# Layers 1 and 3 project queries, keys and values from both partition halves, and split later images inside unrolled softmax loops

### What is the reference?

```python
def _L1_conv_ref(x, gamma, beta, w_qkv, b_qkv, scale, w_out, b_out):
    h = group_norm(x.reshape(B, N, C), gamma, beta)      # 32 groups of 2 channels, eps 1e-3
    q, v, k = jnp.split(h @ w_qkv + b_qkv, 3, axis=-1)
    attn = jax.nn.softmax(scale * jnp.einsum('bnc,bmc->bnm', q, k), axis=-1)
    h = jnp.einsum('bnm,bmc->bnc', attn, v) @ w_out + b_out
    return h.reshape(B, H, W, C) + x

def _L3_attn_ref(E, WQ, WK, WV):                         # E = layer norm of the tokens
    Q, K, V = (jnp.einsum('bsd,ed->bse', E, W) for W in (WQ, WK, WV))
    W = jnp.einsum('bqd,bkd->bqk', Q, K) / sqrt(D)
    M = jnp.where(W == 0, 0, tril)
    x_exp = jnp.exp(W - jnp.max(W, -1, keepdims=True)) * M
    A = x_exp / (jnp.sum(x_exp, -1, keepdims=True) + 1e-9)
    return jnp.einsum('bqk,bkd->bqd', A, V)
```

### Which lines change?

xT now holds 128 partitions x 2048 tokens: partitions 0 to 63 hold the first half of each image, 64 to 127 the second half, with the weights loaded into both halves. The projections are as many matmuls as before, in pairs that take their operands from one partition half and then the other. ScalarE's copies and normalization of xT and the group statistics work on 128 partitions; the statistics of the halves are joined with one more small matmul. Image 0's queries and keys are projected ahead of V, image 1's behind it; images 2 and 3 in quarters (one matmul each) inside the blocks of images 0 and 1. The splits of images 1 to 3 stand between VectorE's and ScalarE's softmax operations, and each image's scores wait for its own parts alone. The loops are written out for all four images. The folding of layer 2's W1 moves into the loop of layer 1, and GpSimd's weight splits go between its copies of keys.

```diff
-        xT = ebuf[0:C, 0:B, :].rearrange("p k l -> p (k l)")
+        xT = ebuf[:, 0:2, :].rearrange("p k l -> p (k l)")
...
-            def attention(f, steps):
+            def attention(f, aside):
 
                 lo, hi = slice(0, C), slice(C, P)
-                for b in range(B):
+
+                def raw_in(b, keys_only):
+
+                    return f * RAWS + (b + 1 if b < 2 else 2 + QUARTERS * (b - 2) + (2 if keys_only else QUARTERS))
+
+                def key_parts(b):
                     h, cols = b % 2, slice(b * L, (b + 1) * L)
-
-                    dve.wait_ge(S["qk_raw"], f * B + b + 1)
+                    dve.wait_ge(S["qk_raw"], raw_in(b, True))
+                    if b >= 2:
+
+                        dve.wait_ge(S["qk2_part"], f * B + b - 1)
                     nc.vector.tensor_copy(k_parts[:, 0, cols], k_raw[:, h, :]).then_inc(S["k1_part"], 1)
                     dve.wait_ge(S["k1_part"], f * B + b + 1)
                     nc.vector.tensor_tensor(k_rest[:, h, :], k_raw[:, h, :], k_parts[:, 0, cols], ALU.subtract)
+
+                def query_parts(b):
+                    h, cols = b % 2, slice(b * L, (b + 1) * L)
+                    dve.wait_ge(S["qk_raw"], raw_in(b, False))
                     nc.vector.tensor_copy(q_parts[0][:, cols], q_raw[:, h, :]).then_inc(S["q1_part"], 1)
                     dve.wait_ge(S["q1_part"], f * B + b + 1)
                     nc.vector.tensor_copy(q_parts[1][lo, cols], q_parts[0][lo, cols])
                     nc.vector.tensor_tensor(q_rest[hi, h, :], q_raw[hi, h, :], q_parts[0][hi, cols], ALU.subtract).then_inc(S["qk_rest"], 1)
-                    if b:
-                        third_parts(f, b - 1)
-                third_parts(f, B - 1)
+
+                def third_parts(b):
+                    h, cols = b % 2, slice(b * L, (b + 1) * L)
+                    dve.wait_ge(S["qk2_part"], f * B + b + 1)
+                    nc.vector.tensor_tensor(q_parts[1][hi, cols], q_rest[hi, h, :], q_parts[0][hi, cols], ALU.subtract)
+                    nc.vector.tensor_tensor(k_parts[lo, 2, cols], k_rest[lo, h, :], k_parts[lo, 1, cols], ALU.subtract).then_inc(S["qk3_part"], 1)
 
...
+                        if more and i == 1 and b:
+                            key_parts(b + 1)
+                        if more and i == 2:
+                            query_parts(b + 1)
+                        if more and i == 4:
+                            third_parts(b + 1)
+                        if i == 5:
+                            aside(b)
...
-                nonlocal link
-                base = link_base[0] + n_link[0]
+                key_parts(0)
+                query_parts(0)
+                key_parts(1)
+                third_parts(0)
+                if not f:
+
+                    dve.wait_ge(S["layer1_pe"], LAYER1_PE["bias"])
+                    nc.vector.tensor_tensor(b1_2[:], ps[:, 0, 0:H2C], b1_2[:], ALU.add).then_inc(S["layer1_dve"], 1)
                 row_max(0, 0)
-                with dve.Fori(0, B - 1) as b:
-                    n_link[0] = 0
-                    link = link_in(b * steps + base)
-                    image(b, True)
-                    assert n_link[0] == steps, n_link[0]
-                n_link[0] = 0
-                link = link_in((B - 1) * steps + base)
-                image(B - 1, False)
-                n_link[0], link_base[0] = 0, base + B * steps
-                link = link_in(link_base[0])
-
-            def third_parts(f, b):
-
-                lo, hi = slice(0, C), slice(C, P)
-                h, cols = b % 2, slice(b * L, (b + 1) * L)
-                dve.wait_ge(S["qk2_part"], f * B + b + 1)
-                nc.vector.tensor_tensor(q_parts[1][hi, cols], q_rest[hi, h, :], q_parts[0][hi, cols], ALU.subtract)
-                nc.vector.tensor_tensor(k_parts[lo, 2, cols], k_rest[lo, h, :], k_parts[lo, 1, cols], ALU.subtract).then_inc(S["qk3_part"], 1)
+                for b in range(B):
+                    image(b, b + 1 < B)
...
+            def fold_experts(b):
+
+                if b:
+                    return
+                for e in range(E):
+                    last = nc.vector.tensor_scalar(W1_2[:, e * H2:(e + 1) * H2], W1_2[:, e * H2:(e + 1) * H2],
+                                                   ln_g2[:, e:e + 1], None, ALU.mult)
+                last.then_inc(S["layer1_dve"], 1)
+
+            attention(0, fold_experts)
...
-            attention(0)
-            for q in range(5):
-                split_weights(q)
+            for b, splits in enumerate(((), (0,), (1, 2), (3, 4))):
+                copy_keys(0, b)
+                for q in splits:
+                    split_weights(q)
...
-                    last = nc.scalar.activation(vS[:, h * 2 * T:(h + 1) * 2 * T, :], banks(4 + 2 * h).rearrange("p (t c) -> p t c", c=C), ACT.Copy)
+                    last = nc.scalar.activation(vS.rearrange("p (b h t) c -> p h b (t c)", b=B, h=2)[:, h], banks(4 + 2 * h).rearrange("p (b f) -> p b f", b=B), ACT.Copy)
                 last.then_inc(S["v_ready"], 1)
-                for b in range(B):
-                    h = b % 2
-                    act.wait_ge(S["qk_mm"], f * B + b + 1)
-                    if b >= 2:
-
-                        act.wait_ge(S["qk_rest"], f * B + b - 1)
+
+                def raw(dst, src, keys):
                     if f:
-                        nc.scalar.activation(q_raw[:, h, :], banks(4 * h), ACT.Copy, scale=C ** -0.5)
-                        nc.scalar.activation(k_raw[:, h, :], banks(4 * h + 2), ACT.Copy).then_inc(S["qk_raw"], 1)
-                    else:
-                        nc.scalar.activation(q_raw[:, h, :], banks(4 * h), ACT.Identity, bias=bq1[:], scale=scale1[:])
-                        nc.scalar.activation(k_raw[:, h, :], banks(4 * h + 2), ACT.Identity, bias=bk1[:]).then_inc(S["qk_raw"], 1)
-                    if b:
-                        second_parts(f, b - 1)
-                second_parts(f, B - 1)
+                        return nc.scalar.activation(dst, src, ACT.Copy, scale=1.0 if keys else C ** -0.5)
+                    if keys:
+                        return nc.scalar.activation(dst, src, ACT.Identity, bias=bk1[:])
+                    return nc.scalar.activation(dst, src, ACT.Identity, bias=bq1[:], scale=scale1[:])
+
+                def raw_quarter(b, j):
+
+                    act.wait_ge(S["qk_mm"], f * RAWS + 2 + QUARTERS * (b - 2) + j + 1)
+                    act.wait_ge(S["qk_rest"], f * B + b - 1)
+                    dst = (k_raw, q_raw)[j // 2][:, b % 2, j % 2 * HALF:(j % 2 + 1) * HALF]
+                    raw(dst, ps[:, 0, :], j < 2).then_inc(S["qk_raw"], 1)
+
+                def second_parts(b):
+
+                    h, cols = b % 2, slice(b * L, (b + 1) * L)
+                    act.wait_ge(S["qk_rest"], f * B + b + 1)
+                    nc.scalar.activation(k_parts[:, 1, cols], k_rest[:, h, :], ACT.Copy)
+                    nc.scalar.activation(q_parts[0][C:P, cols], q_rest[C:P, h, :], ACT.Copy).then_inc(S["qk2_part"], 1)
+
+                for b in range(2):
+                    act.wait_ge(S["qk_mm"], f * RAWS + b + 1)
+                    raw(k_raw[:, b, :], banks(4 * b + 2), True)
+                    raw(q_raw[:, b, :], banks(4 * b), False).then_inc(S["qk_raw"], 1)
+                second_parts(0)
...
+                        if b + 2 < B and i < QUARTERS:
+                            raw_quarter(b + 2, i)
+                        if more and i == 3:
+                            second_parts(b + 1)
...
-                with act.Fori(0, B - 1) as b:
-                    image(b, True)
-                image(B - 1, False)
-
...
+            def transpose_halves(x, done, ready=None, n=0):
+
+                for b in range(B):
+                    if ready and b % 2 == 0:
+                        pe.wait_ge(S[ready], n + b // 2 + 1)
+                    for h in range(2):
+                        for t in range(BT):
+                            last = mm(ps[h * C:(h + 1) * C, 4 + b, t * P:(t + 1) * P], x[:, b * T + h * BT + t, :], ident[:], start=True, stop=True)
+                    last.then_inc(S[done], 1)
+
             def carry(bank, at=0):
 
                 mm(ps[:, bank, at:at + 1], ident[:], ident[:, 0:1], start=True, stop=True)
 
             def attention(f):
                 w_qk, w_v = (w_qk3, WV3) if f else (w_qk1, w_vo)
+                def project(k, b, h, bank):
+
+                    half = slice(h * C, (h + 1) * C)
+                    return mm(ps[:, bank, :], w_qk[half, k, :], xT[half, b * HALF:(b + 1) * HALF], start=True, stop=True)
+
+                def project_image(b):
+                    for k in (1, 0):
+                        for h in range(2):
+                            last = project(k, b, h, 4 * b + 2 * k + h)
+                    last.then_inc(S["qk_mm"], 1)
+
+                def project_quarter(b, j):
+
+                    pe.wait_ge(S["qk_raw"], f * RAWS + 2 + QUARTERS * (b - 2) + j)
```

(125 more changed lines are left out.)

47 lines of the change are left out of this document (20 added, 27 removed).

### What does the profiler show before the change?

One profiled execution on the slowest core, in us unless ns is written; L12 is line 12 of the kernel. 1 busy time (PEld: TensorE's weight loads), 2 busy tenths in 40 slices (PEclk: granted clock), 3 DMA queues, 4 the chain that ended last, 5 costly groups with the idle time before them and its releaser, 6 DMA issues.

```text
span 2276.5 us, 22718 instructions
## 1 busy us (share of the span) xinstructions
PE 1735.8 (76%) x7933; PEld 922.1 (41%) x7933; DVE 1493.8 (66%) x1750; ACT 894.0 (39%) x1155; POOL 1177.7 (52%) x657
## 2 busy tenths in 40 slices
PE   4887778878788888776996693399977961099996
PEld 2332223223223322253785362222444650077774
DVE  6889988898989889966445747822248774033333
ACT  3546645564555464323332100355423221033442
POOL 3888978898889888933510116200000004746553
PEclk7988998898889898875998555599957975599998
DMA  6565655665565555591310001100000000166666
GB/s 169 188 202 191 210 176 178 206 207 196 183 210 201 175 198 192 197 277 48 110 57 1 0 0 34 55 0 0 0 0 1 0 1 21 48 243 234 238 228 164
DMA packets 126070, 286.82 MB, mean 126 GB/s; under 512 B 41145, under 2 KB 73594, under 8 KB 120810
## 3 DMA queue, kind: packets, MB, share of 16 engines
q1 hardware_dynamic: 113018, 221.84, 29.9%
q0 software_dynamic: 12032, 63.37, 8.0%
q10 hardware_dynamic: 928, 0.44, 0.1%
HBM read 251.15 MB, written 36.01 MB: 126 GB/s over the span
## 4 chain that ended last, share of the span: by engine, by line
PE 48%; DVE 26%; POOL 9%; issue 9%; ACT 5%; DMA 2%; SPq 0%; DVEq 0%; POOLq 0%; ACTq 0%
PE ps L1522 14%; PE ps L1955 7%; DVE xs L622 4%; PE ps L1881 4%; POOL gbuf L1123 4%; DVE gbuf L622 4%; PE ps L1746 3%; PE ps L1968 3%; PE ps L1899 3%; DVE ps L605 3%; POOL slot_rows L1195 3%; PE ps L1715 2%; POOL ebuf L1116 2%; PE ps L1732 1%; DVE rowmax L718 1%
## 5 line engine op out<-in xcount | busy, mean ns | idle before, releaser
L1522 PE MATMUL ps<-gbuf,ident 128*128 128x512 f32 x1024 | 533.0, 658 | 0.0
L1123 POOL TENSOR_TENSOR gbuf<-xs,c_sb 128x1024 f32<-128x1024 f32 x128 | 300.5, 2353 | 68.5 <-DVE xs L622 68.2
L1123 POOL TENSOR_TENSOR gbuf<-gbuf,c_sb 128x1024 f32<-128x1024 f32 x128 | 300.0, 2352 | 60.2 <-DVE gbuf L622 55.0
L1522 PEld LDWEIGHTS ps<-gbuf,ident 128*128 128x128 f32 x1024 | 199.9, 206 | 271.2 <-issue 262.2
L1522 PE MATMUL ps<-bc,sel 48*128 48x512 bf16 x352 | 119.1, 423 | 173.0 <-DVE xs L622 97.7
L1073 DVE TENSOR_TENSOR sel<-zs,ps 128x512 f32<-128x512 f32 x117 | 80.5, 688 | 246.5 <-PE ps L1955 246.5
L605 DVE TENSOR_TENSOR ps<-ps,du 128x1024 f32<-128x1024 f32 x176 | 213.6, 1214 | 26.9 <-PE ps L1522 23.9
L622 DVE TENSOR_TENSOR_SCAN gbuf<-ebuf,ps 128x1024 f32<-128x1024 f32 x96 | 219.5, 2286 | 12.1 <-ACT ps L1286 0.5
L1286 ACT ACTIVATE ps<-delta,A_neg 128x1024 f32<-128x1024 f32 x80 | 89.3, 1117 | 288.4 <-DVE gbuf L622 190.7
L1286 ACT ACTIVATE ebuf<-delta,A_neg 128x1024 f32<-128x1024 f32 x176 | 192.8, 1136 | 14.9 <-DVE gbuf L622 8.2
L1116 POOL TENSOR_TENSOR ebuf<-du 128x1024 f32<-128x1024 f32 x80 | 188.4, 2355 | 2.6 <-DMA du<-bc_rows 2.6
(11 more groups left out here) (369 smaller groups left out, 3315.3 us busy)
## 6 DMA issues: line engine op xcount, KB each, us to landing
c_sb<-bc_rows SPq DMA_DIRECT2D x256, 512.0 KB, 3.9
du<-bc_rows SPq DMA_DIRECT2D x80, 512.0 KB, 5.3
slot_rows<-blank SPq DMA_DIRECT2D x16, 784.0 KB, 11.1
expert_rows<-W SPq DMA_DIRECT2D x32, 192.0 KB, 4.9
Xpad<-in_W SPq DMA_DIRECT2D x8, 704.0 KB, 4.9
b_part_rows<-b_parts SPq DMA_DIRECT2D x16, 192.0 KB, 3.7
expert_rows<-zs SPq DMA_DIRECT2D x16, 192.0 KB, 5.0
xin<-in_x SPq DMA_DIRECT2D x8, 256.0 KB, 6.0
```

The costliest lines, as they stand in the source:

```text
L1123: nc.gpsimd.tensor_tensor(hc[:, u % RING, :], hs[u % RING], c_sb[:, u % RING, :], ALU.mult).then_inc(S["hc_ready"], 1)
L1522: last = mm(ps[0:n, first + h, :], lhsT, rhs[:, h * HALF:(h + 1) * HALF], start=start, stop=stop, **kw)
```

### How long did it take before?

| what | us |
|---|---|
| median of 3 runs (2272.72 to 2276.8) | 2276.36 |
| the profiled execution: its own time | 2278.34 |
| its span | 2276.5 |
| TensorE, VectorE, ScalarE, GpSimd busy | 1735.8, 1493.8, 894.0, 1177.7 |
| V projection on TensorE: layer 1, layer 3 | 13.88, 13.91 |
| first softmax block begins: layer 1, layer 3 | at 1081.8, at 1729.5 |
| layer 1's attention ends | at 1236.4 |

### What was predicted before the run?

Ahead of each loop TensorE's work for all four images, then waiting for VectorE's splits, was taken as the cost; in the loops TensorE was nearly full. -60 + 14 + 11 = -35 us, predicting 2241 us, range 2224 to 2257.

### Did it help?

Change in run time: -1.5%.

| | us |
|---|---|
| median before (2272.72 to 2276.8) | 2275.4 |
| median after (2239.97 to 2241.14) | 2240.11 |
| ratio, 95% interval | 0.9847 [0.983, 0.9864] |
| spans of the profiled executions | 2276.5, 2238.2 |

The account below looks back on a forecast made before the run.

Parts of the forecast that it names:

- The forecast that the loops may start once image 0 is split: Ahead of both softmax loops: starting once image 0 is split leaves about 30 us in layer 3, 36 in layer 1.
- 32 and 28 us were forecast to be saved ahead of them: Ahead of the softmax loops: about 32 us saved in layer 1 and 28 in layer 3, from 63 and 54.6 us.
- up to 10 us per layer for the overlap of two row halves: V and projections ahead of each loop: row halves expected to overlap much as column halves did, up to 10 us more off.
- inferred from column halves: Basis for row-half overlap: matmuls on two column halves of the array overlapped, four 512-column records in 1.08 us.
- The quarter projections' 7 us per layer: Inside both loops: sixteen records per layer move in where TensorE is busy, 0.43 us each at full clock, 14 us in all.
- The forecast of 3 us of stalls in layer 1 and 8 in layer 3: Inside both loops: about 21 us of splits per layer join VectorE's work, costing 3 us and 8 us of stalls.
- VectorE's spare time over the whole loop: VectorE's room for splits: layer 1 has room (14.3 of 34 us busy), layer 3 little (23.4 of 28).
- The way to a slower kernel: Inserted splits all stall TensorE, GpSimd triples them in layer 1: 62 + 21 + 14 against 60, about 2313 us; slower 0.03.

### Why was the prediction right on the time, and which of its steps were off?

**What made the kernel faster.** The main cause is the shorter work ahead of the two softmax loops: layer 1's first scores came 43.5 us earlier (82.1 to 38.6 us from the end of the state-space layer) and layer 3's 34.8 us earlier (60.4 to 25.6). The loops then took 12.7 and 25.0 us longer, and the net is 35.3 us (2275.4 to 2240.1). Most of that net comes from the projections on two partition halves and what goes with them, and little from the interleaving: with all splits ahead of the loops again, and the rest of the change kept, the kernel took 2246.5 us, 30.0 below the kernel before. Interleaving as the change has it adds only about 6 us, since it saved 26.9 and 19.5 us more ahead of the loops and gave back 14.2 and 27.3 us in them (166.7 against 152.5, 151.3 against 124.0). How the 30.0 us divide among overlap, clock, image 0's projection ahead of V and the statistics on 128 partitions is shown only in part: with the matmuls of the two halves set apart in the changed kernel it took 12.0 us more, and layer 1's first projection or V matmul began 15.4 instead of 19.1 us from the end of the state-space layer.

**The forecast that the loops may start once image 0 is split** held: 32 and 28 us were forecast to be saved ahead of them. The sizes were off: 43.5 and 34.8. The term that was mis-sized is TensorE's part. The forecast allowed up to 10 us per layer for the overlap of two row halves and took half clock for the rest; the 3.7 us in front of layer 1's projections weren't in it. V alone fell from 13.9 to 4.2 us in layer 1 and to 3.7 in layer 3. With the matmuls of the two halves set apart it took 9.9 and 8.0 us. Two factors multiply in V: TensorE's granted clock stood at 0.50 (1.2 GHz) through 41 us of unbroken work before the change, and at 0.87 to 1.00 in V after it, behind overlapping projections; and the halves overlap. In layer 1 the clock made a factor of about 1.9 (0.21 to 0.11 us for a record) and the overlap about 1.7 (0.11 to 0.064). That matmuls on two row halves overlap at all had been inferred from column halves, and it held: eight records of image 0's projection took 3.78 us at clock 0.50, where four had taken 3.72. The Trainium skill, "TensorE: Matmul & The Clock Gate", section "The mechanism" in Part 3, states that tiles in different row groups overlap; the trace agrees with these numbers.

**The quarter projections' 7 us per layer** (one matmul each, moved into the loops) were close: repeated inside loops that had no splits, eight of them cost 7 to 10 us in layer 3 and at most 10 in layer 1. A single matmul has none of the other half beside it: its two records took 1.12 us in layer 3's loop. Image 0's blocks in layer 1 grew from 4.3 to 5.5 us with one in each.

**The forecast of 3 us of stalls in layer 1 and 8 in layer 3** is the step that failed, in layer 3. There the splits cost about 17 to 20 us: 27.3 us over the loop without splits and projections, less 7 to 10 for the projections. The forecast counted VectorE's spare time over the whole loop and left the clock out. What counts is the block: two or three splits in a row stand ahead of the next block's causal mask on VectorE's queue, TensorE waited 2.50 us behind such a pair, and the granted clock then dropped from 1.00 to 0.51 for 3 us. Against the kernel before, TensorE idled 11.6 us more in this loop and was busy 13.3 us more, with a mean clock of 0.92 instead of 0.95, so only part of the cost is a stall. With the same splits one or two to a block over six blocks, layer 3's loop took 134.2 us instead of 151.3 and the kernel 2221.9 us: about 7.4 us less idle time and 9.6 less busy time, at a mean clock of 0.98. So the cause is where the splits stand, not how much VectorE has to do.

In layer 1 the growth beyond the projections was 4 us or more. That is near the forecast's 3 us, but not by stalls: TensorE's idle time over the loop was 4.6 us before and 4.9 after, and it was busy 12.4 us more. Part of that is the clock, 0.84 over image 2's blocks against 1.00 in the loop without splits. In these blocks VectorE's splits ran beside GpSimd's weight splits, and TensorE waited 2.24 us behind them before the clock fell. With the weight splits behind the last key copy the collision in image 1's blocks was gone and the loop took 168.6 us, no less than 166.7; the one in image 2's blocks was still there. So how much of layer 1's growth GpSimd causes stays open.

**The total was right because misses cancelled:** 78.3 us saved where 60 were forecast, 37.7 given back where 25 were. The forecast was 2241 us and the kernel took 2240.1, and that closeness is luck.

**The way to a slower kernel** that the forecast named, with every split stalling TensorE and GpSimd tripling them in layer 1, did not come about. Single operations did stretch (a copy of 0.42 us took 2.96 beside GpSimd), but layer 1 has no mask on VectorE between exponential and transposes, and TensorE idled only 4.9 us in that loop.

### What carries over to other kernels?

When contractions are 64 rows deep, keep half of the data and a copy of the weights in the other 64 partitions and issue the two halves side by side: here V took 4 instead of 14 us, by the overlap and a higher granted clock in about equal measure. Work moved into a loop should go in single operations behind each step, not in runs: the slack of an engine over the loop is not the slack in front of the operation that others wait for (17 us in one loop here). Before interleaving, measure how much is left once the part ahead of the loop is itself shorter: here 46 us of earlier start were worth about 6 with the splits in a row, and about 25 with layer 3's spread (2221.9 against 2246.5 us).

### What did the runs show of the hardware that was not expected?

- TensorE worked without a gap for 41 us on 64-row matmuls at a granted clock of 0.50. With both halves overlapping the clock rose to 0.87 to 1.00 during V, and with the halves of V apart it fell again, from 0.87 in its first 4.6 us to 0.50 in the next 5.3.
- Two matmuls of one half ahead of two of the other overlapped as well as alternating ones did: 3.79 and 3.78 us for eight records. With sixteen of one half in a row, as in V, they didn't: 9.9 us against 4.2.
- In layer 3's loop TensorE waited 2.3 to 2.7 us for the mask five times. Behind four of these waits (they ended at 1692.7, 1733.0, 1761.5 and 1771.7 us) the granted clock stood at about 0.50 for 3 to 7 us, from at most 2 us later. With the splits spread, the longest wait for the mask was 1.5 us and the clock 1.00 from 1681.5 to 1798.0 us.
- VectorE's two-byte copy of 64x1024 took 0.42 us alone and 2.96 beside GpSimd; eight 128x256 float32 operations took 2.2 and 8.9; row maxima out of PSUM stayed at 1.23. The Trainium skill, "GPSIMD Engine Reference", section "Specifications", names SBUF interfaces shared with VectorE, in contention with its 2-port modes and with two SBUF inputs; the trace agrees for a subtraction of two SBUF operands (1.22 to 2.28 us). Whether the copy ran in a 2-port mode no row here shows.
